# ScalarE rounds the high and middle parts of queries and keys one exponential later in a turn

## The diff under test

In every turn that has both exponentials and new queries and keys, the rounding of the high parts moves from behind the first exponential to behind the second, and the rounding of the middle parts from behind the third to behind the fourth. The instructions, their sizes and their semaphores stay.

```diff
-                        if pr == 0 and la is not None:
+                        if pr == 1 and la is not None:
                             high_parts()
-                        if pr == 2 and la is not None:
+                        if pr == 3 and la is not None:
                             middle_parts()
                         if lr is not None and pr == (3 if lr == 0 else 4):
                             router_input(routed(lr, t.n - 1), lr)
```

## The computation

```python
q = proj(query, Wq, bq); k = proj(key, Wk, bk); v = proj(value, Wv, bv)     # 16 heads of 16
scores = jnp.einsum('bhqd,bhkd->bhqk', q, k) / jnp.sqrt(jnp.float32(hd))
attn = jax.nn.softmax(scores, axis=-1)
ctx = jnp.einsum('bhqk,bhkd->bhqd', attn, v)
return ctx @ Wo + bo
```

## Where the time went without the edit

| | before |
|---|---|
| median of 3 runs (lowest to highest) | 1258.99 us (1258.21 to 1260.54) |
| the profiled execution's own time | 1260.48 us |
| its span in the trace | 1258.2 us |
| TensorE matmul busy | 1091.7 us (87%) |
| VectorE busy | 595.6 us (47%) |
| ScalarE busy | 415.3 us (33%) |
| GpSimd busy | 404.0 us (32%) |
| exponentials, one of them | 192, 1025 ns |
| TensorE's share of the chain that ended last | 70% |

### Profiler output for the unedited kernel

The page is one execution under the profiler, slowest core; times in us unless marked ns, Lnnn a source line. Parts: engine busy times, 40 slices in busy tenths (PEclk is TensorE's granted clock), DMA queues, the critical chain, the costliest instruction groups (busy, mean ns, idle before and its releaser), DMA issues.

```text
span 1258.2 us, 18559 instructions
## 1 busy us (share of the span) xinstructions
PE 1091.7 (87%) x6616; PEld 734.5 (58%) x6616; DVE 595.6 (47%) x2176; ACT 415.3 (33%) x576; POOL 404.0 (32%) x352
## 2 busy tenths in 40 slices
PE   3699998837999999979999999889887289999995
PEld 3356565424666688846666666556553146666665
DVE  4677876563000000266777766878775701111111
ACT  2254444312222211324443445544543032222220
POOL 4353433005143444322211223323320141344433
PEclk9699999867999999979999999999988589999998
DMA  6734554422144333462343322345362032434421
GB/s 178 194 90 132 139 138 115 147 63 72 58 153 149 125 126 101 121 160 86 110 113 108 78 77 77 102 123 132 93 177 86 30 96 68 142 126 120 135 80 39
DMA packets 94640, 140.29 MB, mean 111 GB/s; under 512 B 17560, under 2 KB 74719, under 8 KB 94548
## 3 DMA queue, kind: packets, MB, share of 16 engines
q1 hardware_dynamic: 85332, 114.52, 31.8%
q0 software_dynamic: 9216, 24.58, 6.3%
HBM read 103.41 MB, written 35.66 MB: 111 GB/s over the span
## 4 chain that ended last, share of the span: by engine, by line
PE 70%; DVE 13%; issue 6%; ACT 4%; DMA 4%; POOL 1%; SPq 1%; POOLq 0%; DVEq 0%; ACTq 0%
PE PTT L1684 18%; PE PS L1699 8%; PE PO L1536 8%; PE PS L1477 6%; PE PTT L1521 5%; DVE JUNK L1175 4%; PE PS L1500 4%; PE PM L1699 4%; PE PO L1699 4%; PE PS L1485 3%; PE PM L1561 3%; ACT XINT L870 2%; PE PTT L1519 2%; PE PTT L1526 2%; DVE MX L1170 2%
## 5 line engine op out<-in xcount | busy, mean ns | idle before, releaser
L1684 PE MATMUL PTT<-YALL,WREG 128*128 128x512 f32 (+1 forms) x576 | 227.9, 555 | 3.7 <-issue 2.9
L870 ACT ACTIVATE XINT<-PTT 128x1024 f32<-128x1024 f32 x192 | 191.4, 1025 | 109.4 <-PE PTT L1521 74.7
L1500 PE MATMUL PS<-STK 96*128 96x256 bf16 x768 | 144.1, 290 | 47.2 <-DVE MX L1175 28.0
L1684 PEld LDWEIGHTS PTT<-YALL,WREG 128*128 128x128 f32 x576 | 111.1, 194 | 112.0 <-issue 108.2
L649 POOL TENSOR_TENSOR RSTD<-VE,POWH 128x2 f32<-128x2 f32 x48 | 34.4, 716 | 392.2 <-DVE VE L1010 391.9
L1521 PE MATMUL PTT<-STK 99*128 99x256 bf16 (+1 forms) x768 | 142.0, 284 | 20.6 <-ACT XINT L870 15.5
L1500 PEld LDWEIGHTS PS<-STK 96*128 96x128 bf16 x768 | 58.6, 101 | 128.7 <-DVE MX L1175 62.4
L1699 PE MATMUL PS<-WREG,STK 128*128 128x256 f32 x512 | 113.0, 379 | 0.0
L1521 PEld LDWEIGHTS PTT<-STK 99*128 99x128 bf16 (+1 forms) x768 | 74.6, 101 | 59.4 <-ACT XINT L870 26.0
L1175 DVE CUSTOM_DVE_ANT_0 JUNK<-PS,XINT 128x256 bf16<-128x256 f32 x256 | 94.2, 418 | 31.2 <-PE PS L1500 29.5
L1699 PEld LDWEIGHTS PS<-WREG,STK 128*128 128x128 f32 x512 | 97.4, 190 | 18.2 <-issue 5.7
(11 more groups left out here) (195 smaller groups left out, 1613.2 us busy)
## 6 DMA issues: line engine op xcount, KB each, us to landing
WREG<-in_w SPq DMA_DIRECT2D x32, 1024.0 KB, 6.2
query_key_parts<-QKP SPq DMA_DIRECT2D x24, 768.0 KB, 3.7
STK<-query_key_parts SPq DMA_DIRECT2D x96, 192.0 KB, 3.5
STK<-query_key_parts SPq DMA_DIRECT2D x96, 128.0 KB, 3.5
STK<-query_key_parts SPq DMA_DIRECT2D x96, 64.0 KB, 3.8
YALL<-in_ctxT SPq DMA_DIRECT2D x16, 256.0 KB, 3.1
WQKV<-in_wqkv SPq DMA_DIRECT2D x3, 768.0 KB, 5.1
Xall<-in_x SPq DMA_DIRECT2D x8, 256.0 KB, 6.7
```

The costliest lines, as they stand in the source:

```text
L870: nc.scalar.activation(PT[pr % 4].rearrange("p h a t -> p (h a t)"), PTT[pr % 2][:, :, :].rearrange("p h k -> p (h k)"), ACT.Exp).then_inc ...
L1500: ins = mm(bk[:, h * T:(h + 1) * T], QS[q.par][0:KSTK, 2 * hp + h, a * P:(a + 1) * P], KS[q.par][0:KSTK, 2 * hp + h, :], start=True, stop= ...
L1684: ins = mm(PTT[k % 4 // 2][:, k % 2, 0:cols.stop - cols.start], W1[par][:, c, f * P:(f + 1) * P], ZT[par][:, c, cols], start=(c == 0), sto ...
```

## Measured

The edit saved 0.56% of the run time.

| | before | after |
|---|---|---|
| median of 10 runs (lowest to highest) | 1258.07 us (1252.49 to 1261.26) | 1250.99 us (1245.52 to 1256.38) |
| the profiled execution's own time | 1260.48 us | 1253.0 us |
| its span in the trace | 1258.2 us | 1250.8 us |
| ratio to before, 95% interval | | 0.9944 [0.9924, 0.9964] |

A forecast was written before the change was run, and what follows sets the result against it. TensorE, in a ring with ScalarE, was taken to set the pace, waiting for the second exponential. Waits of 10.1 us less 1 to 2 us given back left about 8.5 us: 1250.5 us predicted, range 1246.5 to 1256 us.

The forecast's parts named there:

- What bounds the kernel: Attention turns: TensorE idles 0.37, 0.39, 0.79 us (layers 0, 1, 2) for the second exponential, held by the 1.04 us high-parts rounding.
- Nothing later on ScalarE moves back: ScalarE, attention turns: third exponential starts where it did; the fourth fills the gap from GpSimd's subtraction beginning 0.9 us later.
- The sum, 6 x 0.37 + 8 x 0.39 + 6 x 0.79 = 10.1 us: TensorE's waits for the second exponential, over twenty turns of layers 0, 1 and 2 with exponential and rounding: 10.1 us won.
- What is given back in layer 0: SyncE's queue: stores about 1 us later delay the negated maxima's load; 1 to 2 us off, shared with layer 2's VectorE.
- VectorE as the limit in layer 2: Layer 2 turns where VectorE becomes the limit: part of the 1 to 2 us taken off, shared with layer 0's load.
- The other side: Late stores delay every turn's maxima load about 1 us beyond the win, 20 x 0.2 us net: about 1263 us; slower 0.05.

## Review

### Why the prediction was right, and where it missed

- **What bounds the kernel.** The prediction said that TensorE stood still for the second exponential of a turn because the rounding of the high parts was ahead of it on ScalarE. Shown. This is the main cause of the result: with both roundings one exponential later the wait of 0.79 us in a turn of layer 2 is gone, and such a turn takes 24.4 us instead of 25.3 at a full clock. The kernel went from 1258.07 to 1250.99 us, against 1250.5 us predicted (1246.5 to 1256).
- **Nothing later on ScalarE moves back.** The prediction said that the other exponentials would not start later for it. Right, and it hangs on the second line of the change, which the prediction passed over quickly. With the high parts moved and the middle parts left behind the third exponential the kernel took 1264.43 us: ScalarE stood 1.31 us for GpSimd's subtraction, the fourth exponential stood behind that, and TensorE 1.33 us behind it. With the middle parts alone moved it took 1258.12 us. The two moves are one change.
- **The sum, 6 x 0.37 + 8 x 0.39 + 6 x 0.79 = 10.1 us.** It took TensorE's wait in one turn of each layer times the number of turns. Near in all, its terms less so. Undisturbed turns became shorter by 0.55 us in layer 0 (26.34 to 25.79), 0.29 us in layer 1 (27.00 to 26.71) and 0.88 us in layer 2 (25.31 to 24.43), which makes 3.3 + 2.3 + 5.3 = 10.9 us if every turn of a layer wins alike (the first turn of layer 2 won only 0.6, from 24.20 us in the trace with the middle parts alone moved to 23.63). The terms were also of two kinds: 0.37 and 0.79 us were waits of matmuls, the 0.39 us of layer 1 the wait of a weight load, beside which the matmuls stood still for some 0.12 us. An idle time in a row of the trace is what one engine waited, not what the turn is worth.
- **What is given back in layer 0.** The way was seen, the size missed: the prediction had the stores about 1 us later and the load of the negated maxima late behind them in SyncE's queue, and took 1 to 2 us off for this and for layer 2 together. This is the term that was mis-sized. The stack loads came 1.6 us later in a turn, and layer 0 gave back all that it had won and more: 185.3 us for its seven turns against 182.7 before, 5.3 us above the 180.0 us that it took with two stores of 256 KB each moved behind that load. The last turn but one, which the prediction left out, gave back 2.8 us (22.9 to 25.7 us): TensorE waited 4.17 us there for the load instead of 2.27. The mechanism was only half seen. In most turns the load was issued at once, as it had been before, so the queue of issues was not what held it; it landed late with the stacks and stores issued ahead of it still under way, the DMA engines at a share of 1.00 behind its issue, where they had been at 0.62. A run in which ScalarE's queue issued the load took 1255.5 us; there a context load of 256 KB also came to stand ahead of it in four turns, all four of them late, so it does not tell what a queue of its own is worth. With the stores moved behind the load the changed kernel took 1246.63 us and the kernel before 1258.57 us, which ties the loss to the late parts.
- **VectorE as the limit in layer 2.** The prediction took something off for turns in which TensorE would wait for VectorE instead. The idle time of TensorE's matmuls for the maxima that VectorE takes in layer 2 did rise, but only from 8.3 to 9.6 us over the trace, and that of its weight loads from 21.7 to 27.9; a turn there still won 0.88 us, more than the wait of 0.79 us that went. Nothing had to be taken off.
- **Not foreseen: the clock.** The step from 1260.48 us to 1253.0 us between the two profiled executions is made of different pieces than the prediction's. The granted clock explains at least 3.6 us of layer 2 in the trace before, as the kernel with the middle parts alone moved, whose turns are otherwise the same, had layer 2 3.6 us shorter with one turn below 1.00 instead of four. The last turn but one went the other way: its longer wait for the load came with a mean clock of 0.87 instead of 0.93. How much of the 7.1 us between the medians is the clock is open, as there is one trace of each kernel and the number of such turns differs between them.
- **The other side.** The forecast's way to a slower kernel, 1263 us through late loads in every turn, did not come about: in layer 0 every turn waited for this load, but in layer 1 none did and in layer 2 one of six.

That the time came out within half a microsecond of the forecast is partly chance. The turns won somewhat more than forecast (10.9 against 10.1 us), late loads gave back much more (some 5 us in layer 0 and up to 2.8 us in the last turn but one, against 1 to 2 us), and in the traces the clock, which the forecast did not have, brought at least 3.6 us. The interval of the ratio, 0.9924 to 0.9964, leaves a win of 4.5 to 9.6 us.

### What to carry to other kernels

Where one engine both feeds a ring of banks and does side work, put the side work where the ring does not wait for it, and move the second half of a chain with the first: left behind, it made ScalarE wait 1.31 us for GpSimd in the middle of the ring, more than the 1.04 us of the rounding itself. Then ask what the side work feeds. Its result went through the DMA engines, in each turn as a store of 768 KB and 12 stack loads of 1536 KB together, and 1.6 us of delay there held up a 24 KB load that the next turn began with. A small load that a turn waits for is better issued ahead of bulky stores that nobody waits for; here that was worth nothing before the change and about 4 us by the medians after it (their intervals overlap; layer 0 alone was 5.3 us shorter).

### What the runs showed of the hardware

- A load of 24 KB on ScalarE's queue was used 5.8 us behind its issue in one turn, with a wait, and 3.7 us behind it in another, with none, in the same kernel and at the same place of a turn, with the DMA engines at a share of 1.00 behind each of these two issues. So the share alone does not tell whether a small load is late. In the late one both stores and a context load, 256 KB each, had been issued ahead of it behind the stacks, in the other only one store.
- TensorE's granted clock differed between kernels in layer 2. With the high parts in their old place 8 of 18 turns (three traces) had a mean clock of 0.93 or 0.94, with the high parts alone moved 5 of 6, and with both moved (in layer 2) none of 24 (four traces). The last of the six turns was at 0.93 or 0.94 in all four traces without both moves and at 1.00 in all four with them. A mean below 1.00 means that part of the turn ran at the lower of the two levels, 1.2 instead of 2.4 GHz; the two such turns that can be compared took 0.9 and 1.4 us more (26.21 and 26.68 against 25.30 us). The fall came at one place: in all four turns of the trace of before within 1 us of the end of TensorE's wait for the second exponential, as at 833.70 us, where the mean clock was 1.00 in the microsecond before 833.79 and 0.52, 0.50 and 0.50 in the three behind it. The Trainium skill, page "TensorE: Matmul & The Clock Gate", Part 1, says that the clock is held back by default and released by activity; the traces agree in that the kernels with less idle time at the start of the turn had fewer such turns. That this wait is the cause is not shown: no run isolates it, and a turn with the same two waits, 0.75 and 0.79 us, stayed at 1.00 in the same trace.
- The last turn but one had a mean clock of 0.81 to 0.87 in all four traces with both roundings moved in layers 1 and 2, where TensorE waited 3.2 to 4.4 us at its start for the load of the maxima. In the four traces without both moves it waited 2.3 us, and the clock was 0.93 in two, 1.00 with the high parts alone moved, and 0.86 in the kernel before with its stores moved. So the low clock there is not the change's alone.
